# A written-out order for the last four chunks of an attention stage, and constants of the next stage prepared earlier

**Profiler page.** How to read it: one execution, slowest core, us unless ns; L and a number is a source line. 1 busy time by engine, 2 the same in 40 slices (tenths; PEclk the granted TensorE clock), 3 DMA queues, 4 the chain that set the end, 5 groups by cost and what they waited for, 6 DMA issues and landing times. The chain is left out here.

```text
span 1137.5 us, 30783 instructions
## 1 busy us (share of the span) xinstructions
PE 1076.4 (95%) x11592; PEld 793.4 (70%) x11604; DVE 798.0 (70%) x1529; ACT 697.2 (61%) x1249; POOL 880.1 (77%) x1088
## 2 busy tenths in 40 slices
PE   2889999999999999999999999999999999965998
PEld 0567777778777777777777777777777777632443
DVE  5545767776776777767767767677766777766887
ACT  3566665666565666666666656666666666515996
POOL 4457787888778888888788878888788888842999
PEclk7899999999999999999999999999999999987999
DMA  7222333333333333333333333333333332421994
GB/s 259 56 57 56 88 87 92 87 87 90 89 91 87 89 94 95 94 86 86 92 85 94 81 94 87 85 90 89 90 89 87 90 90 58 131 78 51 376 356 186
DMA packets 73926, 120.80 MB, mean 106 GB/s; under 512 B 16433, under 2 KB 16945, under 8 KB 73778
## 3 DMA queue, kind: packets, MB, share of 16 engines
q1 hardware_dynamic: 72144, 116.98, 35.1%
q10 hardware_dynamic: 1634, 1.85, 0.6%
HBM read 36.97 MB, written 31.46 MB: 60 GB/s over the span
## 5 line engine op out<-in xcount | busy, mean ns | idle before, releaser
L534 PE MATMUL unit<-xt_hi,w_hi 128*128 128x256 f16 x1000 | 275.2, 275 | 12.3 <-DVE w_lo L1122 7.9
L534 PE MATMUL unit<-xt_hi,w_lo 128*128 128x256 f16 x1000 | 275.2, 275 | 0.0
L534 PE MATMUL unit<-xt_lo,w_hi 128*128 128x256 f16 x1000 | 275.1, 275 | 0.0
L785 ACT ACTIVATE relu<-unit,qk_bias_scaled 128x256 f32<-128x256 f32 x250 | 117.9, 472 | 186.1 <-PE unit L534 186.1
L1010 DVE SCALAR_TENSOR_TENSOR x_ring<-sc,x_ring 128x512 f16<-128x512 f32 x256 | 175.3, 686 | 56.2 <-ACT x_ring L827 52.5
L414 POOL TENSOR_TENSOR qk_lo<-f_t,qk_hi 128x512 f16<-128x512 f32 x128 | 149.4, 1167 | 55.8 <-ACT qk_hi L804 55.6
L827 ACT ACTIVATE x_ring<-sc 128x512 f16<-128x512 f32 x256 | 147.8, 591 | 67.3 <-PE sc L580 67.3
L431 POOL TENSOR_SCALAR_AFFINE_SELECT x_ring<-x_ring 128x512 f16<-128x512 f16 x256 | 164.2, 642 | 30.7 <-DVE x_ring L1010 24.2
L433 POOL TENSOR_SCALAR_AFFINE_SELECT x_ring<-x_ring 128x512 f16<-128x512 f16 x256 | 168.4, 658 | 0.0
L534 PEld LDWEIGHTS unit<-xt_hi,w_hi 128*128 128x128 f16 x1000 | 98.7, 99 | 31.8 <-DVE w_lo L1122 8.8
L534 PEld LDWEIGHTS unit<-xt_lo,w_hi 128*128 128x128 f16 x1000 | 98.7, 99 | 18.0 <-issue 0.3
(11 more groups left out here) (200 smaller groups left out, 2732.5 us busy)
## 6 DMA issues: line engine op xcount, KB each, us to landing
stack<-qk_hi SPq DMA_DIRECT2D x504, 64.0 KB, 2.0
xs<-x SPq DMA_DIRECT2D x64, 256.0 KB, 2.7
stack<-qk_lo SPq DMA_DIRECT2D x256, 64.0 KB, 2.0
out<-res SPq DMA_DIRECT2D x64, 256.0 KB, 3.7
x_spill<-xs SPq DMA_DIRECT2D x56, 256.0 KB, 2.3
x_ring<-x_spill SPq DMA_DIRECT2D x56, 256.0 KB, 4.2
stack<-qkv_wt SPq DMA_DIRECT2D x4, 768.0 KB, 11.4
x_ring<-out_wt SPq DMA_DIRECT2D x1, 1024.0 KB, 5.1
```

Of the source, the lines that this page charges most:

```text
L534: mm = pe.matmul(dst[:, 0:GT], wp[:, k, f:f + P], xp[:, g % 2, k, :], start=(n == 0), stop=(n == len(terms) - 1))
L785: act.activation(relu[:, i % 4, :], src[:, 0:GT], ACT.Relu, bias=qk_bias_scaled[:, f:f + 1]).then_inc(qk_done, 1)
```

**Starting point.**

| what | value |
|---|---|
| device time, median of 3 | 1138.6 us |
| device time of the profiled execution | 1139.31 us |
| span of the profiled execution | 1137.5 us |
| PE busy | 1076.4 us (95%) |
| DVE busy | 798.0 us (70%) |
| ACT busy | 697.2 us (61%) |
| POOL busy | 880.1 us (77%) |

**Reference program.**

```python
x = x + attn(layernorm(x)); x = x + ffn(layernorm(x))
# attn: 16 heads of 32
q = relu(q) + 1e-6; k = relu(k) + 1e-6
kv = cumsum(einsum('bhld,bhle->bhlde', k, v), axis=2)
num = einsum('bhld,bhlde->bhle', q, kv)
den = maximum(einsum('bhld,bhld->bhl', q, cumsum(k, axis=2))[..., None], 1e-6)
out = (num / den) @ out_w.T + out_b
# ffn: one scale for the whole tensor
x_scale = maximum(abs(x2).max() / 127.0, 1e-5)
x_int8 = clip(round(x2 / x_scale), -128, 127)
out = (x_int8 @ weight_int8.T) * x_scale * weight_scale.T + bias
```

**Patch.** Three things. The loops of all engines end early, and what is left of the last four to seven chunks is written out call by call, in another order. The output projections of the last two chunks use the two banks of the projections (`unit`) in place of `misc`. And the constants of stage two are made during early groups in idle parts of a ring buffer: the int8 weights are loaded in loop turn n = 6 and converted in turn n = 12, and the ten steps of the bias row are done one in each turn from g = 4 on. In stage two five small steps come after the first quantised tile, and the scaling of `dq` after the second.

```diff
-            ffn_i8 = slab.bitcast(I32)[:, 0:E].rearrange("p (c n) -> p c n", c=EC)
+            ffn_i8 = spare.bitcast(I32)[:, 7 * E:8 * E].rearrange("p (c n) -> p c n", c=EC)
+            is_zero, w_inverse = spare[:, 5 * E:6 * E], spare[:, 6 * E:7 * E]
...
+            def out_bank(c):
+
+                return unit[:, unit_bank[("late", c % GROUP)], :] if c >= N - GROUP else misc[:, :]
...
 SP:
-                for n in range(-LEAD, N + LEAD, GROUP):
+                for n in range(-LEAD, N - 2, GROUP):
...
+                    if n == 3 * GROUP:
+                        load_ffn()
...
+                sp.wait_ge(ffn_w_ready, 2)
+                sp.wait_ge(bias_step, BIAS_STEPS)
...
 TensorE, transpose_attn:
-                    if c > 0:
+                    if c >= N - GROUP:
+                        take_bank("late", c % GROUP, x1_ready, upto(c))
+                    elif c > 0:
...
 TensorE, after the loop, the end of its list:
+                keys_values(N - 3, 1)
+                scores(N - 1, 0)
+                project_out(N - 4)
+                scores(N - 1, 1)
+                keys_values(N - 2, 0)
+                scores(N - 1, 2)
+                transpose_attn(N - 3)
+                keys_values(N - 2, 1)
+                scores(N - 1, 3)
+                outputs(N - 2, 0)
+                outputs(N - 2, 1)
+                project_out(N - 3)
+                transpose_attn(N - 2)
+                outputs(N - 1, 0)
+                outputs(N - 1, 1)
+                project_out(N - 2)
+                transpose_attn(N - 1)
+                project_out(N - 1)
...
 ScalarE:
+                    if n == 6 * GROUP:
+                        convert_ffn()
...
-                act.wait_ge(sc_ready, upto(N - 3, 4))
-                act.dma_start(ffn_i8, ffn_wt.rearrange("(c p) n -> p c n", p=P)).then_inc(consts_loaded[6], 16)
-                act.wait_ge(consts_loaded[6], 16)
-                act.activation(ffn_w[:, :, :], ffn_i8.bitcast(I8), ACT.Copy).then_inc(ffn_w_ready, 1)
...
 VectorE:
-                    if n == N - 2:
-                        bias_parts()
...
+                    prepare_bias(g - 4)
...
-                    if n == N - 6:
-                        weight_inverse(0)
...
-                    if n == N - 4:
-                        weight_inverse(1)
...
 VectorE, after the loop, the end of its list:
+                split_attn(N - 3)
+                x1_moments(N - 4)
+                normalise(N - 2)
+                split_scores(N - 1, 2)
+                split_scores(N - 1, 3)
+                residual(N - 3)
+                split_attn(N - 2)
+                x1_moments(N - 3)
+                normalise(N - 1)
+                residual(N - 2)
+                split_attn(N - 1)
+                x1_moments(N - 2)
+                residual(N - 1)
+                x1_moments(N - 1)
...
 VectorE, stage two:
+                        if first and t == 0:
+                            split_inverse()
                         quantise(i, t, first)
+                        if first and t == 0:
+                            fill_row()
+                        if first and t == 1:
+                            scale_columns()
```

More of the change, by code:

```diff
@@ L291, in build @@
                      ("kt", 0), ("qk", 7), ("xt", 0), ("v", 0))
-            unit_bank = {u: n % 2 for n, u in enumerate(UNITS)}
+            LATE = (("late", 0), ("late", 1))
+            unit_bank = {u: n % 2 for n, u in enumerate(UNITS + LATE)}
+            def out_bank(c):
+                return unit[:, unit_bank[("late", c % GROUP)], :] if c >= N - GROUP else misc[:, :]
             sum_banks = [o[:, 0, :], o[:, 1, :], st[:, :]]
@@ L350, in _, with load_ffn @@
                 stack_part(0, 1, 2, 0)
-                for n in range(-LEAD, N + LEAD, GROUP):
+                def load_ffn():
+                    sp.wait_ge(wo_lo_done, 1)
+                    sp.dma_start(ffn_i8, ffn_wt.rearrange("(c p) n -> p c n", p=P)).then_inc(consts_loaded[6], 16)
+                for n in range(-LEAD, N - 2, GROUP):
                     g = n // GROUP
@@ L477, in _ @@
                 pool.wait_ge(own_head_ready, 3)
-                for n in range(-LEAD, N + LEAD, GROUP):
+                for n in range(-LEAD, N - 4, GROUP):
                     g = n // GROUP
@@ L500, in _ @@
                     split_values(n + 2)
+                mask(N - 4, 0)
+                split_qk(N // GROUP - 1, 0)
+                split_values(N - 3)
+                add_bias(N - 4)
+                split_qk(N // GROUP - 1, 1)
+                mask(N - 4, 1)
+                mask_state(N - 5)
+                mask(N - 4, 2)
+                mask(N - 4, 3)
+                split_qk(N // GROUP - 1, 2)
+                mask(N - 3, 0)
+                split_state(N - 5)
+                split_qk(N // GROUP - 1, 3)
+                mask(N - 3, 1)
+                add_bias(N - 3)
+                mask_state(N - 4)
+                mask(N - 3, 2)
+                split_values(N - 2)
+                add_bias(N - 2)
+                split_state(N - 4)
+                mask(N - 3, 3)
+                mask(N - 2, 0)
+                mask(N - 2, 1)
+                split_values(N - 1)
+                mask(N - 2, 2)
+                mask_state(N - 3)
+                mask(N - 2, 3)
+                split_state(N - 3)
+                mask(N - 1, 0)
+                mask_state(N - 2)
+                mask(N - 1, 1)
+                split_state(N - 2)
+                mask(N - 1, 2)
+                mask(N - 1, 3)
+                add_bias(N - 1)
             @block.tensor
@@ L595, in transpose_attn @@
                     for i in range(EC):
-                        mm = pe.transpose(misc[:, i * P:(i + 1) * P],
+                        mm = pe.transpose(out_bank(c)[:, i * P:(i + 1) * P],
                                           attn[:, 4 * i:4 * i + 4, :].rearrange("p h d -> p (h d)"), ident[:, :])
@@ L609, in project_out @@
                     for n, (k, wp, xp) in enumerate(terms):
-                        mm = pe.matmul(misc[:, :], xp[:, k, :], wp[:, k, :], start=(n == 0), stop=(n == len(terms) - 1))
+                        mm = pe.matmul(out_bank(c), xp[:, k, :], wp[:, k, :], start=(n == 0), stop=(n == len(terms) - 1))
                     mm.then_inc(op_ready, 1)
@@ L741, in _ @@
                     scores(n + 1, 1)
+                scores(N - 5, 2)
+                keys_values(N - 6, 1)
+                project_v(N // GROUP - 2, 1)
+                transpose_attn(N - 7)
+                scores(N - 5, 3)
+                transpose_x(N - 1)
+                outputs(N - 6, 0)
+                outputs(N - 6, 1)
+                transpose_keys(N - 5)
+                project_qk(N // GROUP - 1, 0)
+                scores(N - 4, 0)
+                scores(N - 4, 1)
+                project_out(N - 7)
@@ new lines, in _ @@
+                outputs(N - 5, 0)
+                project_qk(N // GROUP - 1, 1)
+                transpose_attn(N - 6)
+                scores(N - 4, 2)
+                outputs(N - 5, 1)
+                keys_values(N - 5, 0)
+                project_qk(N // GROUP - 1, 2)
+                scores(N - 4, 3)
+                project_qk(N // GROUP - 1, 3)
+                project_qk(N // GROUP - 1, 4)
+                keys_values(N - 5, 1)
+                project_qk(N // GROUP - 1, 5)
+                project_qk(N // GROUP - 1, 6)
@@ new lines, in _ @@
+                transpose_keys(N - 4)
+                scores(N - 3, 0)
+                project_qk(N // GROUP - 1, 7)
+                project_out(N - 6)
+                scores(N - 3, 1)
+                keys_values(N - 4, 0)
+                project_v(N // GROUP - 1, 0)
+                keys_values(N - 4, 1)
+                scores(N - 3, 2)
+                transpose_attn(N - 5)
+                outputs(N - 4, 0)
+                outputs(N - 4, 1)
+                scores(N - 3, 3)
+                project_v(N // GROUP - 1, 1)
@@ new lines, in _ @@
+                project_out(N - 5)
+                scores(N - 2, 0)
+                transpose_keys(N - 3)
+                scores(N - 2, 1)
+                outputs(N - 3, 0)
+                transpose_attn(N - 4)
+                scores(N - 2, 2)
+                keys_values(N - 3, 0)
+                scores(N - 2, 3)
+                transpose_keys(N - 2)
+                outputs(N - 3, 1)
+                keys_values(N - 3, 1)
+                scores(N - 1, 0)
+                project_out(N - 4)
@@ L854, in split_attn @@
                     act.wait_ge(at_ready, upto(c))
-                    act.activation(at_hi[:, :, :], misc[:, :].rearrange("p (c n) -> p c n", c=EC), ACT.Copy).then_inc(at_hi_done, 1)
+                    act.activation(at_hi[:, :, :], out_bank(c).rearrange("p (c n) -> p c n", c=EC), ACT.Copy).then_inc(at_hi_done, 1)
                 def halve_out_weights():
@@ L909, in _, with convert_ffn @@
```

(171 more changed lines are left out.)

**After the run.** Faster: a run takes 1.5% less time than it did.

The changed kernel takes 1121.8 us, the median of four runs (1120.91 to 1122.14), against 1138.66 us before (1136.71 to 1139.4, four runs): a ratio of 0.9853, 95% interval 0.9836 to 0.987. That is 16.9 us, or 1.5%. The profiled execution after has a span of 1119.1 us, 18.4 us less than the profiled one before.

A forecast was written before the change was run, and what follows sets the result against it. TensorE was taken to bound stage one until the last projections, then a chain of small waits through the last chunks. 13.5 us there plus 1 in the passage less 2 in the steady part gave 12.5 us off: 1126 us, range 1120 to 1132.

The forecast's parts named there:

- The last chunks' term: End of stage one: about 11 us needed after chunk N-1's products, so 11 to 16 us come off, counted as 13.5.
- the case without a move: Last chunks: GpSimd stays where it is, and stage one ends near 1022 us, against near 1017 if pulled forward.
- The steady part's price: Steady chunks: weights' conversion (1.9 us of ScalarE) and two reciprocals (1.7 us each) cost 1 to 3 us, counted as 2.
- The passage's 1 us: Passage to stage two: about 1 us comes off as small VectorE steps move behind the first quantised tile.
- the clock of 0.50: Chunk N-2's output projection: its 12 matmuls run at 0.50 before the change; chunk N-1's matmuls were allowed 2.6 to 5 us.
- The way to a slower time: From chunk N-5 on: five engines' lists fit badly, eating the 13 us, ending at about 1142 us; chance of slower 0.04.

**Why the prediction was right, and where it was off.**

The forecast was 1126 us within 1120 to 1132, from a sum of 13.5 us off the last chunks, 1 us off the passage to stage two and 2 us paid in the steady part. Measured were 1121.8 us against 1138.66. The direction, the place and the waits that it named were right; all three terms were off in size. The first measured 17.6 us and not 13.5, the second nothing and not 1, the third 0.3 us and not 2. That makes 17.3 us where the forecast had 12.5, beside 16.9 us between the medians; the errors mostly added up, and the range of 6 us to either side took them in. The two profiled executions lie 18.4 us apart, 1.17 of them from before the first changed instruction.

**The main cause.** Stage two can't start before the last chunk's statistics. Counted from the same event in the steady part (the residual of chunk 52 of 64), they came after 147.22 us before and after 129.63 us in the changed kernel: 17.59 us less, which is all of the gain. It has two parts, divided by the end of GpSimd's last mask (it masks the score tiles) of chunk N-1, which lets go the last products of TensorE. That mask ends 5.80 us sooner, and the stretch behind it, from there to the copy of the statistics, went from 23.17 to 11.38 us, 11.79 us less. Behind the mask it was VectorE's list, executed in order, that set the end in the kernel before: other work stood in it before the low fp16 half (`at_lo`) that the output projection waits for. The same division of the runs in which parts of the change were put in or taken out, us gained over the kernel before:

| kernel | last mask sooner | stretch behind it shorter | sum |
|---|---|---|---|
| before, VectorE's order of the last two turns alone | 0.51 | 7.51 | 8.02 |
| before, constants early alone | 1.13 | 5.59 | 6.72 |
| before, both | 1.17 | 8.36 | 9.53 |
| changed kernel | 5.80 | 11.79 | 17.59 |
| changed, VectorE's statistics at their old places | 5.89 | 7.75 | 13.64 |
| changed, one bank for all output projections | 5.50 | 10.38 | 15.88 |
| changed, bias row among the last chunks | -1.80 | 9.95 | 8.15 |

So VectorE's order and the early constants bring 8.36 of the 11.79 us behind the mask with the other engines' order as it was, and putting the statistics back in the changed kernel costs 4.0 us there (1126.16 us in all). The bank is worth 1.4 us there, 1.71 us in all (1123.56 us). The mask is another matter: 4.63 of its 5.80 us come only with the written-out orders, and they need a VectorE without the bias row, which made it 7.60 us later (1129.94 us in all). So the main cause is the late, unneeded work in VectorE's list (8.36 us behind the mask when it alone is moved), and the second is the written-out order ahead of the mask (4.63 us). Which engine's written order brings these 4.63 no run took apart. One piece is seen in GpSimd's own list: in the kernel before an addition of the output bias, 1.28 us, stood between the last two pairs of masks, though VectorE had done the score tile for the last pair by 1005.12 us; in the changed kernel the last of these additions stands behind the masks.

```profile
1007.01 1.28 POOL L392 TENSOR_TENSOR xs<-xs,o_bias 128x512 f32<-128x512 f32 x1
1008.24 0.63 POOL L431 TENSOR_SCALAR_AFFINE_SELECT x_ring<-x_ring 128x512 f16<-128x512 f16 x1
...
1002.17 0.64 POOL L448 TENSOR_SCALAR_AFFINE_SELECT x_ring<-x_ring 128x512 f16<-128x512 f16 x1
1002.78 1.27 POOL L407 TENSOR_TENSOR xs<-xs,o_bias 128x512 f32<-128x512 f32 x1
```

The first two lines are of the kernel before, the last two of the changed one.

**Why the pieces don't add.** In the kernel before, a better order of VectorE's last two turns and the early constants take away the same wait of TensorE (4.42 us before chunk N-2's projection) and the same half clock behind it, so both together give 9.53 us and not 14.7. In the old order VectorE also had holes (it waited 4.17 and 4.62 us for TensorE's last two projections), so late bias parts could be hidden there by order alone. The new order has fewer: VectorE is busy 14.1 us of the 15 from 990 to 1005 us. But most of what a late bias row costs there is paid sooner: 7.80 of the 9.44 us are lost by the residual of chunk N-5, to the five steps with the divisions, between 971 and 989 us. GpSimd then waited 3.02 and 2.51 us for score tiles that stood behind them in VectorE's list, and TensorE was busy 16.5 us of the 20 from 970 to 990, where it is busy 19.5 in the changed kernel. The second reciprocal also stood 11.6 us earlier than in the kernel before, counted from chunk 52's residual, so 9.44 us is not what moving the row out of its old places was worth; in the old order that was 6.72 us.

The ten steps took 9.8 us together there, and 7.9 us early: the addition to the weights' scale took 1.53 us beside a GpSimd tensor_tensor, 0.68 us in its early place. The Trainium skill, SBUF — State Buffer, section SBUF: two separate sides, says that a VectorE instruction with two SBUF inputs and a GpSimd one that reads SBUF hold a shared pair of ports in turn, and that the later one is blocked for the whole instruction; the trace agrees: the GpSimd instruction ran from 972.07 to 973.41 us, the VectorE one from 972.43 to 973.96.

**The last chunks' term, 13.5 us, was too small.** It had the work behind chunk N-1's products as about 11 us and let GpSimd's last mask come 3 to 5 us sooner, and took the middle of that case and the one in which it doesn't move. The last mask instruction of chunk N-1 ended at 1009.47 us before and at 1002.81 after; less the 0.86 us by which the executions were already apart, that is 5.8 us sooner. From the end of that mask (1002.81) to the copy of the statistics (1014.19) were 11.4 us. The products themselves ended at 1003.98, so the work behind them took 10.2 us where 11 were forecast. So the chain behind the masks was sized well; how far the masks move was not. The kernel before shows room that the case without a move left out: GpSimd had gaps of 1.09 and 0.50 us behind VectorE between 999 and 1004 us, the addition of 1.28 us in front of its last masks, and was busy only 7.8 of the 10 us from 980 to 990, where it is busy all 10 in the changed kernel.

**The steady part's price, 2 us, was too large.** Between chunks 8 and 10 the changed kernel loses 0.31 us, where the int8 weights are converted (1.91 us of ScalarE). It is the conversion that costs them: with the bias row back among the last chunks and the conversion still early, the same 0.30 us are lost there. The ten bias steps, two of them reciprocals of 1.74 us, leave one mark from chunk 10 to 52, 0.34 us at chunk 39, which is made up for at chunk 40. Engines that are busy 61% and 72% beside a saturated TensorE took in 2 us pieces one at a time.

**The passage's 1 us did not come.** The first quantised tile did start sooner after the last statistics, by 1.14 us (6.12 against 7.26 us after the copy's start). But TensorE transposes three tiles before its first multiplication, and small steps that stood before the first tile now stand between the tiles (in the trace four behind the first, not five), the scaling of 0.48 us right before the third: that tile ended 8.5 us after the copy's start, where it had been 8.4. The first dequantised tile came 11.46 us after the copy's start before and 11.43 us after it in the changed kernel. The step that failed was to count a sooner first tile as a sooner start; the third tile decides.

**The clock.** The prediction saw the clock of 0.50 in chunk N-2's projection and allowed 2.6 to 5 us for one. From the end of the low half to the residual chunk N-2 took 5.4 us before and chunk N-1 4.6 us; the last one takes 2.9 us in the changed kernel, with the clock at 1.00. So about 4 of the 17.6 us (5.4 and 4.6, less 2.9 each) are clock. No run changed the clock alone, so this share is read from durations and not shown by itself. The half clock of chunk N-2 came after 4.42 us of standing still, and in the changed kernel, whose longest waits behind 1000 us are 1.33 and 1.41 us up to the last projection, every matmul of these projections takes the 0.38 or 0.39 us of the full clock. The Trainium skill, TensorE: Matmul & The Clock Gate, section Part 1: The HAM clock gate (the "warmup" mystery), has the array at 1.2 GHz after idle time and at 2.4 GHz when kept busy; the traces agree on the two levels. The length of one wait does not tell which of them comes. With VectorE's order alone changed, the last projection ran at 0.50 behind waits of 1.54 and 1.42 us; in the changed kernel with the statistics put back, chunk N-2's projection ran at the full clock right behind a wait of 2.02 us.

**The way to a slower time** that was named, lists that fit badly from chunk N-5 on, did not happen in the changed kernel. It did show for two chunks: the residual of chunk 57 came 2.25 us later relative to the steady part than before, and that of chunk 58 0.86 us later; chunk 59 was level, and the order paid off from chunk 60 on.

What stays open: the prices of single parts put back (9.44, 3.95 and 1.71 us) are no shares of the 17.59 us and need not add up to it. The 4.63 us by which the written-out orders bring the last mask forward were not divided between TensorE, GpSimd and ScalarE, and no run has the new order with the bias row at exactly its old places.

**What to carry to other kernels.**

In the last turns of a software pipeline the limit changes from the busiest engine to a chain through all of them, so read that stretch by itself: work that nobody there waits for (statistics, constants of the next stage) belongs either in the steady turns, where another engine is the limit, or behind the instruction that the next engine waits for. Two repairs of one wait don't add, and a part has one price when it is put into the old kernel and another when it is taken out of the finished one (6.72 and 9.44 us for the bias row, 8.02 and 3.95 us for VectorE's order); neither is its share of the gain. Before counting a sooner first tile as a gain, find which tile the next engine really needs.

**What the runs showed of the hardware that was not expected.**

A VectorE tensor_tensor of 128x512 float32 (two steps of the bias row) took 0.68 us in an early group with GpSimd idle, 1.00 and 0.80 us in the kernel before, and 1.39 and 1.53 us where a GpSimd tensor_tensor with SBUF inputs had started 0.36 to 0.38 us before it. A reciprocal of 256 float32 values a partition took 1.74 or 1.75 us in every place, more than twice a tensor_tensor of 512. And a convert of 2048 int8 values a partition, put between two steps of a saturated pipeline, cost 0.31 us of its 1.91; a run with the conversion early and the bias row late loses the same.
